# Attention products of a fused graph network taken in three rounded passes, with low parts subtracted on GpSimd and VectorE and a shorter elu

## The diff under test

The attention products use `split3` with rounded high parts and low parts. ScalarE writes the rounded values (`wh`) and GpSimd subtracts for the low part (`wl`), into `ht_hi` and `ht_lo`. In layers 0 and 1 the rounded turned tile goes alternately to `tp` (the memory of `tprob`) and `th` (the memory of `h`), and VectorE subtracts it from PSUM into `pl` (the memory of `prob`); so two turned tiles of a slot can be under way. In layer 3 ScalarE scales the values (`sc`, before on VectorE) and rounds the weights into `edge` (`hp`), and GpSimd subtracts (`lp`). The elu takes max(-x, 0) on ScalarE, exp of its negative on ScalarE, and one VectorE step (add -1, max with x) in place of two. The step lists are laid anew; the spacing in `STARTS` goes from 61.17 to 64.77.

```diff
-STARTS = [0.00, 61.17, 122.35, ...
+STARTS = [0.00, 64.77, 129.54, ...
...
+        prob, pl = aliased("prob", "pl", [P, T, N])
+        tprob, tp = aliased("tprob", "tp", [P, N])
+        h, th = aliased("h", "th", [P, T, WS])
...
+        def turned_hi(s, t):
+            return th[s][:, 0:2, 0:D] if t % 2 else tp[s][:].rearrange("p (q d) -> p q d", q=2)
... gpsimd
+                elif what == "wl":
+                    pool.wait_ge(whh_ready[s], 12 * n + 4 * GAT_OF_LAYER[i] + t + 1)
+                    pool.tensor_tensor(ht_lo[s][:, t, :], h[s][:, t, 0:D], ht_hi[s][:, t, 0:D].bitcast(F32),
+                                       ALU.subtract).then_inc(whl_ready[s], 1)
+                elif what == "lp":
+                    pool.wait_ge(pt_ready[s], 14 * n + 10 + t + 1)
+                    pool.tensor_tensor(pl[s][:, t, :], prob[s][:, t, :], edge[s][:, t, :].bitcast(F32),
+                                       ALU.subtract).then_inc(pl_ready[s], 1)
... scalar
+                elif what == "wh" and i != 3:
+                    act.wait_ge(wh_ready[s], 12 * n + 4 * g + t + 1)
+                    act.activation(ht_hi[s][:, t, 0:D], h[s][:, t, 0:D], ACT.Copy).then_inc(whh_ready[s], 1)
+                elif what == "sc":
+                    act.wait_ge(inv_ready[s], 12 * n + 8 + t + 1)
+                    act.activation(h[s][:, t, 0:D], h[s][:, t, 0:D], ACT.Copy, scale=inv_sum[s][:, t:t + 1])\
+                        .then_inc(neg_ready[s], 1)
+                elif what == "wh":
+                    act.wait_ge(neg_ready[s], 12 * n + 4 + t + 1)
+                    act.activation(ht_hi[s][:, t, 0:D], h[s][:, t, 0:D], ACT.Copy).then_inc(whh_ready[s], 1)
+                elif what == "hp":
+                    act.wait_ge(p_ready[s], 12 * n + 8 + t + 1)
+                    act.activation(edge[s][:, t, :], prob[s][:, t, :], ACT.Copy).then_inc(pt_ready[s], 1)
... tp
-                        done = 4 * i + t if g or t else 0
-                        act.wait_ge(att_ps[s], 12 * n + done)
+                    if t == 1:
+                        act.wait_ge(whl_ready[s], 12 * n + 4 * g + 2)
+                    elif t or i or n:
+                        act.wait_ge(att_ps[s], 12 * n + 4 * i + max(t - 1, 0))
-                    act.activation(tprob[s][:], ps[s][:, 1, :], ACT.Copy).then_inc(pt_ready[s], 1)
+                    act.activation(turned_hi(s, t), halves(ps[s][:, 1, :]), ACT.Copy).then_inc(pt_ready[s], 1)
... elu (the one of layer 3, on/ox/om, alike)
+                elif what == "cn":
+                    act.wait_ge(u_ready[s], 8 * n + 4 * i + 2 * t + 2)
+                    act.activation(prob[s][:, 2 + t, :], prob[s][:, t, :], ACT.Relu, scale=-1.0).then_inc(neg_ready[s], 1)
                 elif what == "ce":
-                    act.activation(prob[s][:, 2 + t, :], prob[s][:, t, :], ACT.Exp).then_inc(ce_ready[s], 1)
+                    act.activation(prob[s][:, 2 + t, :], prob[s][:, 2 + t, :], ACT.Exp, scale=-1.0)\
+                        .then_inc(ce_ready[s], 1)
... vector
-                elif what == "cm":
-                    dve.tensor_scalar(prob[s][:, 2 + t, :], prob[s][:, 2 + t, :], 1.0, -1.0, ALU.min, ALU.add)\
-                elif what == "cx":
-                    dve.tensor_tensor(prob[s][:, 2 + t, :], prob[s][:, t, :], prob[s][:, 2 + t, :], ALU.max)\
+                elif what == "cx":
+                    dve.scalar_tensor_tensor(out=prob[s][:, 2 + t, :], in0=prob[s][:, 2 + t, :], scalar=-1.0,
+                                             in1=prob[s][:, t, :], op0=ALU.add, op1=ALU.max).then_inc(elu_ready[s], 1)
-                elif what == "sc":
-                    dve.tensor_scalar(h[s][:, t, 0:D], h[s][:, t, 0:D], inv_sum[s][:, t:t + 1], None, ALU.mult)\
+                elif what == "pl":
+                    dve.wait_ge(pt_ready[s], 14 * n + 4 * i + t + 1)
+                    dve.tensor_tensor(halves(pl[s][:, t, :]), halves(ps[s][:, 1, :]), turned_hi(s, t).bitcast(F32), ALU.subtract)\
+                        .then_inc(pl_ready[s], 1)
... tensor, pd of layers 0 and 1 (that of layer 3 alike, with edge and pl)
-                    for j in range(T):
-                        mm = pe.matmul(ps[s][:, 0, 0:D], tprob[s][:, j * P:(j + 1) * P], h[s][:, j, 0:D],
-                                       start=(j == 0), stop=(j == T - 1))
+                    if t == 0:
+                        pe.wait_ge(whl_ready[s], 12 * n + 4 * g + 4)
+                    pe.wait_ge(pl_ready[s], 12 * n + 4 * i + t + 1)
+                    split3(ps[s][:, 0, 0:D],
+                           [(turned_hi(s, t)[:, j // 2, (j % 2) * P:(j % 2 + 1) * P], pl[s][:, t, j * P:(j + 1) * P],
+                             ht_hi[s][:, j, 0:D], ht_lo[s][:, j, :]) for j in range(T)]).then_inc(att_ps[s], 1)
```

More of the change, by code:

```diff
@@ L19 @@
 GAT_OF_LAYER = {0: 0, 1: 1, 3: 2}
[L24 to L28, removed]
@@ L29 @@
-DVE_PREPARE = [(35.99, 'g0', 0), (47.35, 'g1', 0), (59.98, 'g3', 0)]
-POOL_PREPARE = [(61.85, 'lo3', 0), (75.55, 'cl', 0), (75.57, 'cl', 1), (75.59, 'cl', 2), (75.61, 'cl', 3)]
-PE_PLAN = """
[L32 to L40, removed]
+STARTS = [0.00, 64.77, 129.54, 194.32, 259.09, 323.86, 388.63, 453.41, 518.18, 582.95, 647.72, 712.49,
+          777.27, 842.04, 906.81, 971.58, 1036.36, 1101.13, 1165.90, 1230.67, 1295.44, 1360.22, 1424.99,
+          1489.76, 1554.53, 1619.31, 1684.08, 1748.85, 1813.62, 1878.39, 1943.17, 2007.94]
@@ new lines @@
+PE_PREPARE = [(16.36, 'w1t', 0)]
+ACT_PREPARE = [(13.40, 'hi0', 0), (17.51, 'hi1', 0), (29.77, 'hi3', 0), (35.99, 'ch', 0), (36.01, 'ch', 1), (36.03, 'ch', 2), (36.05, 'ch', 3)]
+DVE_PREPARE = [(16.34, 'g0', 0), (18.99, 'g1', 0), (32.50, 'g3', 0)]
+POOL_PREPARE = [(35.98, 'lo3', 0), (41.24, 'cl', 0), (41.26, 'cl', 1), (41.28, 'cl', 2), (41.30, 'cl', 3)]
+PE_PLAN = """
+    13.835:tn:0:0 16.426:tn:0:1 17.022:vl:0:0 17.615:vl:0:1 20.692:vl:0:2 21.984:vl:0:3 29.786:ot:0:0
+    37.965:tr:0:0 45.583:tr:0:1 47.643:pd:0:0 51.454:tr:0:2 51.760:pd:0:1 54.752:tr:0:3 55.555:pd:0:2
+    59.654:pd:0:3 61.082:tn:1:0 68.162:tn:1:1 69.037:vl:1:0 70.069:vl:1:1 72.494:vl:1:2 72.918:vl:1:3
+    75.551:ot:1:0 81.693:tr:1:0 85.715:tr:1:1 90.466:pd:1:0 92.503:tr:1:2 96.405:pd:1:1 97.113:tr:1:3
+    99.467:pd:1:2 103.074:pp:0:0 103.942:pd:1:3 118.295:tn:2:0 125.672:pp:0:1 127.458:tn:2:1 130.905:wc:0:0
+    131.995:wc:0:1 134.188:wc:0:2 135.798:wc:0:3 141.097:ag:0:0 143.170:ag:0:1 145.357:ag:0:2 146.614:ag:0:3
+    147.582:tn:3:0 152.497:wc:1:0 153.939:tn:3:1 160.020:wc:1:1 161.201:wc:1:2 166.111:wc:1:3 174.371:ag:1:0
+    176.364:ag:1:1 179.374:ag:1:2 181.741:ag:1:3 196.117:tn:4:0 199.345:tn:4:1 202.250:vl:3:0 204.798:vl:3:1
+    207.305:vl:3:2 207.970:vl:3:3 210.290:ot:3:0 253.275:pd:3:0 255.018:pd:3:1 255.305:pd:3:2 257.317:pd:3:3
@@ L41 @@
 """
 ACT_PLAN = """
[L43 to L52, removed]
@@ L53 @@
-    227.286:ex:3:2 227.500:ex:3:3 228.927:ox:3:0 231.318:ox:3:1 241.261:ox:3:2 241.262:ox:3:3
+    15.983:hi:0:0 16.655:hi:0:1 19.026:cp:0:0 19.638:cp:0:1 22.382:wh:0:0 22.904:cp:0:2 23.228:wh:0:1
+    26.396:cp:0:3 29.796:pr:0:0 32.329:pr:0:1 32.342:wh:0:2 35.994:ex:0:0 37.544:wh:0:3 39.951:pr:0:2
+    40.811:tp:0:0 41.227:ex:0:1 41.337:pr:0:3 46.142:tp:0:1 47.671:ex:0:2 48.817:ro:0:0 51.464:tp:0:2
+    52.978:ex:0:3 55.545:ro:0:1 56.330:tp:0:3 58.152:ro:0:2 59.664:ro:0:3 66.298:hi:1:0 68.693:hi:1:1
@@ new lines @@
+    69.047:cp:1:0 71.959:wh:1:0 72.450:cp:1:1 72.465:wh:1:1 73.353:cp:1:2 73.363:wh:1:2 75.452:cp:1:3
+    75.462:wh:1:3 77.267:pr:1:0 77.277:pr:1:1 77.729:pr:1:2 78.876:ex:1:0 80.448:pr:1:3 81.703:tp:1:0
+    83.998:ex:1:1 89.290:tp:1:1 89.615:ex:1:2 93.156:ex:1:3 93.380:tp:1:2 100.459:tp:1:3 123.034:pt:0:0
+    124.315:hi:2:0 125.682:pt:0:1 130.531:hi:2:1 133.008:yh:0:0 133.018:yh:0:1 134.291:yh:0:2 137.587:yh:0:3
+    145.977:cn:0:0 145.987:ce:0:0 149.766:hi:3:0 151.151:cn:0:1 152.228:ce:0:1 154.625:hi:3:1 157.411:yh:1:0
@@ new lines @@
+    160.327:yh:1:1 167.031:yh:1:2 169.383:yh:1:3 185.586:cn:1:0 185.596:ce:1:0 186.802:cn:1:1 187.797:ce:1:1
+    198.822:hi:4:0 200.267:hi:4:1 203.412:cp:3:0 206.297:cp:3:1 207.315:cp:3:2 210.173:cp:3:3 211.095:pr:3:0
+    212.388:pr:3:1 218.069:ex:3:0 222.963:pr:3:2 223.082:hp:3:0 224.438:ex:3:1 227.065:pr:3:3 228.545:hp:3:1
+    230.307:sc:3:0 231.845:ex:3:2 233.318:wh:3:0 235.703:hp:3:2 237.447:ex:3:3 237.753:sc:3:1 241.230:wh:3:1
+    243.370:hp:3:3 244.281:sc:3:2 246.388:sc:3:3 246.667:wh:3:2 247.481:wh:3:3 253.285:on:3:0 253.295:ox:3:0
@@ L54 @@
+    255.028:on:3:1 257.227:ox:3:1 258.048:on:3:2 258.058:ox:3:2 262.179:on:3:3 262.189:ox:3:3
 """
 DVE_PLAN = """
[L56 to L69, removed]
@@ L70 @@
-    231.330:om:3:0 234.110:oc:3:1 239.020:om:3:1 241.704:oc:3:2 241.705:om:3:2 241.706:oc:3:3 242.913:om:3:3
+    4.564:mk:0:0 5.047:mk:1:0 7.688:mk:2:0 11.299:st:0:0 11.309:av:0:0 11.938:st:0:1 13.192:av:0:1
+    13.497:nm:0:0 16.416:nm:0:1 17.012:lo:0:0 17.570:lo:0:1 32.519:qq:0:0 34.047:qq:0:1 45.573:pl:0:0
```

(110 more changed lines are left out.)

4 lines of the change are left out of this document (removed).

## The program it belongs to

```
for each layer:  h = max(layernorm(x), 0);  x = x + layer(h, adj)
attention layer:
    Wh = h @ W                                   # 512x256
    e  = leaky_relu(Wh @ a_own + (Wh @ a_other).T, 0.2)
    p  = softmax(where(adj, e, -big))            # over rows of e; over columns in layer 3
    out = p @ Wh                                 # 512x512 by 512x256
    layer 0: relu(out); layer 1: out; layer 3: elu(out)
layer 2, twice:  h = elu(h @ w_root + b + sum_r (mask_r.T @ h / deg_r) @ w_rel[r])
```

## Where the time went without the edit

| | before |
|---|---|
| device time, median of 3 | 1977.26 us (1976.8 to 1979.31) |
| profiled execution: time, span | 1976.58 us, 1974.8 us |
| TensorE busy (matmul) | 1913.9 us, 97% |
| VectorE busy | 1680.3 us, 85% |
| ScalarE busy | 1265.1 us, 64% |
| GpSimd busy | 589.0 us, 30% |
| chain that ended last | PE 93%, DVE 3%, ACT 1%; pd lines L573 22%, L583 11% |
| granted TensorE clock | 0.992 of full |

### Profiler output for the unedited kernel

The page is one execution under the profiler, slowest core; times in us unless marked ns, Lnnn a source line. Parts: engine busy times, 40 slices in busy tenths (PEclk is TensorE's granted clock), DMA queues, the critical chain, the costliest instruction groups (busy, mean ns, idle before and its releaser), DMA issues.

```text
span 1974.8 us, 35788 instructions
## 1 busy us (share of the span) xinstructions
PE 1913.9 (97%) x12164; PEld 1712.5 (87%) x12164; DVE 1680.3 (85%) x4928; ACT 1265.1 (64%) x2824; POOL 589.0 (30%) x915
## 2 busy tenths in 40 slices
PE   4899999999999999999999999999999999999995
PEld 3789988989998989998989998989998989898874
DVE  6688888898888898888898888898888898888874
ACT  3666666676666676666676666676666676666652
POOL 3233223333223333223333223333223333223311
PEclk9999999999999999999999999999999999999997
DMA  5001111011111011111011111011111011110000
GB/s 186 1 1 43 44 44 39 6 43 44 44 43 35 10 43 44 43 44 35 10 44 44 43 44 35 10 44 43 44 44 36 9 44 43 44 43 12 1 12 22
DMA packets 53491, 72.29 MB, mean 37 GB/s; under 512 B 1728, under 2 KB 36544, under 8 KB 53312
## 3 DMA queue, kind: packets, MB, share of 16 engines
q1 hardware_dynamic: 53312, 70.00, 10.8%
HBM read 53.22 MB, written 16.78 MB: 35 GB/s over the span
## 4 chain that ended last, share of the span: by engine, by line
PE 93%; DVE 3%; DMA 1%; ACT 1%; issue 1%; POOL 0%; SPq 0%; POOLq 0%; DVEq 0%; ACTq 0%
PE ps L573 22%; PE ps L493 11%; PE ps L583 11%; PE ps L495 10%; PE ps L494 10%; PE ps L529 7%; PE ps L621 6%; PE ps L624 6%; PE ps L561 5%; PE ps L553 2%; PE ps L595 1%; DMA prob<-adj 1%; DVE prob L441 0%; DVE prob L419 0%; DVE pen L392 0%
## 5 line engine op out<-in xcount | busy, mean ns | idle before, releaser
L573 PE MATMUL ps<-h,tprob 128*128 128x256 f32 x2048 | 486.0, 382 | 8.0 <-ACT tprob L329 6.9
L573 PEld LDWEIGHTS ps<-h,tprob 128*128 128x128 f32 x2048 | 373.2, 190 | 61.2 <-ACT prob L316 3.9
L320 ACT ACTIVATE prob<-prob,neg_max 128x512 f32<-128x512 f32 x384 | 274.3, 716 | 7.0 <-DVE neg_max L441 7.0
L441 DVE CUSTOM_DVE_ANT_0 prob<-prob,pen 128x512 f32<-128x512 f32 x384 | 266.1, 700 | 8.8 <-ACT prob L316 8.5
L309 ACT ACTIVATE ht_hi<-ps 128x512 fp32r<-128x512 f32 x320 | 191.6, 599 | 118.3 <-PE ps L529 116.5
L419 DVE TENSOR_SCALAR prob<-xs,mean_var,rstd 128x256 f32<-128x256 f32 x512 | 235.1, 505 | 37.2 <-POOL rstd L278 37.1
L316 ACT ACTIVATE prob<-ps,h 128x512 f32<-128x512 f32 x384 | 256.2, 687 | 3.7 <-PE ps L553 1.9
L583 PE MATMUL ps<-h,prob 128*128 128x256 f32 x1024 | 244.6, 382 | 6.0 <-DVE h L480 6.0
L278 POOL TENSOR_TENSOR rstd<-var_eps,half_t 128x2 f32<-128x2 f32 x256 | 241.8, 945 | 20.0
L493 PE MATMUL ps<-wg_hi,ht_hi 128*128 128x258 f32 x768 | 235.7, 307 | 2.1 <-DVE ht_lo L429 1.1
L313 ACT ACTIVATE h<-ps 128x258 f32<-128x258 f32 x384 | 147.7, 385 | 136.0 <-PE ps L495 132.0
(11 more groups left out here) (73 smaller groups left out, 3941.6 us busy)
## 6 DMA issues: line engine op xcount, KB each, us to landing
prob<-adj SPq DMA_DIRECT2D x32, 1024.0 KB, 5.4
xs<-x SPq DMA_DIRECT2D x32, 512.0 KB, 3.8
out<-xs SPq DMA_DIRECT2D x32, 512.0 KB, 4.2
tprob<-L_gnn_a SPq DMA_DIRECT2D x2, 256.0 KB, 7.2
prob<-L_gnn_w_root SPq DMA_DIRECT2D x2, 256.0 KB, 8.8
prob<-L_gnn_w_rel SPq DMA_DIRECT2D x2, 256.0 KB, 8.1
tprob<-L_gnn_W SPq DMA_DIRECT2D x1, 256.0 KB, 4.7
h<-L_gnn_W SPq DMA_DIRECT2D x1, 256.0 KB, 8.9
```

The costliest lines, as they stand in the source:

```text
L320: act.activation(prob[s][:, t, :], prob[s][:, t, :], ACT.Exp, scale=-1.0, bias=neg_max[s][:, t:t + 1], accum_out=row_sum[s][:, t:t + 1])\
L441: dve.tensor_tensor_reduce(prob[s][:, t, :], prob[s][:, t, :], penalties[s][:, t, :], -1.0, -LOWEST, ALU.add, ALU.min, neg_max[s][:, t:t + ...
L573: mm = pe.matmul(ps[s][:, 0, 0:D], tprob[s][:, j * P:(j + 1) * P], h[s][:, j, 0:D], start=(j == 0), stop=(j == T - 1))
```

## Measured

Change in run time: -3.6%.

The changed kernel took 1905.22 us (median of 4, 1902.71 to 1908.27) beside 1977.03 us for the kernel before on the same chip: a ratio of 0.9635, 95% interval 0.9619 to 0.9650, so 72 us or 3.6% faster.

What follows compares the result with a forecast made beforehand. TensorE set the pace; its work after a 3.5 us saving would allow 58.2 us a graph (1865 us), but waits from the fixed order, longer chain and four slots bring 63.3 us a graph, about 2025 us, range 1925 to 2095.

Steps and rivals of the forecast that it cites:

- TensorE set the pace: Before the change, mid-run, TensorE was busy 61.67 of 61.70 us, VectorE had 54.4 and ScalarE 41.3 us of work.
- the size of the saving: On TensorE, each of 384 attention products falls from 1.73 to 1.44 us: 111 us in all, 3.5 us a graph.
- I expect waits on TensorE that more than use up the 3.5 us: On TensorE, waits were to outweigh the saving: 63.3 us a graph against 58.2 us of TensorE's own work.
- three engines within 8% of each other: TensorE about 58.2, VectorE near 54.5 and ScalarE about 54 us a graph, all in fixed order.
- a longer way for each graph: Each turned tile waits 0.68 us more; the last attention waits for ScalarE's rounding, then some 9 us of GpSimd subtractions.
- the four slots: With only four slots, a graph must pass in four intervals, while its own chain grows.
- the added hop of 0.68 us: Between turning and product, each turned tile waits a further 0.68 us.
- ScalarE's share: ScalarE gets 640 steps at 0.385 us and 256 at 0.595 us: 399 us, 12.5 us a graph, to about 54 us.
- VectorE's share: VectorE gains 256 subtractions (175 us) and loses 384 steps at about 0.44 us (169 us), staying near 54.5 us a graph.
- GpSimd's share: GpSimd gets 384 subtractions at 0.743 us and 128 twice as wide, 475 us; 33 us a graph with the old.
- The base of the sum: The time one graph takes before the change, taken as about 61.70 us, with TensorE busy 61.67 of it.
- The side that was named as the other one: Slot slack takes up the longer chain; TensorE nearly full at about 59.5 us a graph, 1905 us; faster had chance 0.28.

## Afterwards

### Why the prediction missed: TensorE's waits were a fifth of what was forecast

The forecast was 2025 us in a range of 1925 to 2095 us, slower than before; the kernel took 1905 us, 72 us faster.

- **The main cause of the gain: cheaper attention products on an engine that was full.** That TensorE set the pace was right (busy 1199 of 1200 us in the middle of the run), and so was the size of the saving: 3.5 us a graph forecast, 3.6 us measured, of which 2.6 us reached the interval between graphs. Putting back only the float32 products in the changed kernel gave 2001.8 us, so the products are worth 97 us; without them the rest of the change makes the kernel 26 us slower than before. The Trainium skill, "FP8 and Floating Point Precision", section "TensorE Precision Notes", says that true float32 takes four passes through the array. The trace agrees in direction only: a product of a 128-row tile took 1.73 us in float32, and the twelve rounded matmuls that replace it start about 0.12 us apart, so about 1.44 us. That is 0.83 of the float32 price, where three passes for four would give 0.75; the trace shows a float32 matmul as two records and not as four passes.
- **The step that failed: "I expect waits on TensorE that more than use up the 3.5 us".** The sum held 5.1 us of waits a graph (63.3 less 58.2 us of work), and no row priced them; the measured idle time was 1.09 us a graph, 0.05 before. The forecast took three engines within 8% of each other, a longer way for each graph, and a step list spaced at 64.77 us, and read them as an interval of 63.3 us. The numbers in the step lists only set an order; the graphs came every 56.67 us. Nor did the four slots force a longer interval: a slot's turn, four intervals, got shorter, from 237 to 227 us, with the longer way inside it.
- **What kept the waits small: order and second turned tile together, in part argued.** The forecast counted the added hop of 0.68 us for each turned tile but not that the next tile can be turned, copied and subtracted while the product before it waits. With the copy made to wait for the product before it, nothing else changed, the changed kernel took 2169.6 us, 264 us more. The kernel before, with its one tile and given the changed order, took 2147.2 us, 171 us more than in its own order. So this order, which turns a tile ahead of the product, needs the second tile, and the order by itself is no source of the gain. Whether an order made for one tile would also have kept the waits small after the change is not shown.
- **ScalarE's share** was forecast at 12.5 us more a graph and was 10.2 us more. The steps on that engine overlap in the record (in the changed kernel its groups add up to 2080 us where it was busy 1598 us), so adding their lengths overstates its work.
- **VectorE's share** was forecast at 0.2 us more and was 2.3 us more. The step counts were right, and the 0.44 us for each step taken away, the scaling's price, was a little high for the two clamps (417 and 404 ns). What had no term is that steps grow beside GpSimd's: the score step went from 700 to 783 ns, the normalising step from 505 to 595 ns and the elu's last step of layer 2 from 688 to 785 ns. With GpSimd's 384 value subtractions cut to 8 columns they took 690, 562 and 688 ns, and the kernel 1883.0 us: the slowed VectorE steps give back about 22 us of the gain, as far as one run that also shortens GpSimd's own steps can tell. The Trainium skill, "GPSIMD Engine Reference", section "Specifications", states that GpSimd shares its SBUF interfaces with VectorE and contends with its instructions that have two SBUF inputs or use a two-port mode. The score step has two SBUF inputs, and the trace agrees with that part: 783 ns beside 690, while a step of 128x512 with one input in PSUM kept its 677 ns.
- **GpSimd's share** was forecast at 33 us a graph and was 33.0, by errors that cancel: the new subtractions took 521 us of the run where 475 were forecast, and two older groups took 51 us less than before.
- **The base of the sum** was 61.7 us a graph, the total divided by 32. The interval in the middle was 59.26 us; some 78 us of the run were filling and draining, and the change made that 93 us, another 15 us that no term held.
- **The side that was named as the other one**, TensorE nearly full and 1905 us, is what came about. Faster was given a chance of 0.28, though the profile had shown no wait on TensorE to start from: the waits were argued from nearness. That its number is the measured one to the microsecond is luck: it put 1.3 us on the work with no row behind them, and the run had 1.0 us more idle time and 0.5 us of filling and draining a graph.

What stays open: what sets the changed kernel's 56.67 us beside GpSimd's interference. With the pass of the weights' low part left out, TensorE was busy 3.4 us less a graph and the run only 10 us shorter; with GpSimd's value subtractions cut to 8 columns as well it was 34 us shorter, and TensorE and VectorE were each idle for 7% of the middle. Nor was it measured what the shorter elu gives and what the steps added to ScalarE cost, each by itself.

### What to carry to other kernels

Where one engine is full and the others are not, count what a change takes off that engine as the gain, and take off it only waits that you can name and price; engines busy 88% (ScalarE) and 96% (VectorE) of the middle cost TensorE 1 us in 57 here. Look for what the new steps have between them and the full engine: an order of steps and the buffers at the point where a tile is handed over belong together (one turned tile in place of two cost 264 us in the new order, and the new order 171 us in the kernel with one). When work moves to GpSimd, allow for VectorE's steps on SBUF to grow (by 12 to 18% on average here), and take the interval from two like steps of different items, not from the total.
